# Router logits carried through the output projection, squares summed on ScalarE, and other pieces for the first tile copies

**Profiler page.** One profiled execution on the slowest core, in us unless ns is written; L12 is line 12 of the kernel. 1 busy time (PEld: TensorE's weight loads), 2 busy tenths in 40 slices (PEclk: granted clock), 3 DMA queues, 4 the chain that ended last, 5 costly groups with the idle time before them and its releaser, 6 DMA issues.

```text
span 496.3 us, 14455 instructions
## 1 busy us (share of the span) xinstructions
PE 415.3 (84%) x4569; PEld 363.0 (73%) x4570; DVE 305.6 (62%) x833; ACT 233.7 (47%) x504; POOL 259.5 (52%) x318
## 2 busy tenths in 40 slices
PE   1877068999988888888787898999999999999980
PEld 1544046787767666767566797999889999999980
DVE  4986048887787878787955554694445554545430
ACT  3786013566656464646453545443334444444430
POOL 5845112321455555545435567677666665655561
PEclk9999667999999999999979999999999999999995
DMA  8920344545565546466656423423354443333225
GB/s 223 250 82 26 71 103 84 83 90 82 81 118 88 119 69 114 80 118 189 190 164 194 124 39 55 58 47 61 61 75 61 55 57 48 49 42 47 21 27 180
DMA packets 74617, 46.24 MB, mean 93 GB/s; under 512 B 8502, under 2 KB 71320, under 8 KB 74392
## 3 DMA queue, kind: packets, MB, share of 16 engines
q1 hardware_dynamic: 58906, 34.84, 31.2%
q0 software_dynamic: 12272, 8.92, 13.7%
q10 hardware_dynamic: 3392, 1.88, 1.6%
HBM read 18.12 MB, written 14.20 MB: 65 GB/s over the span
## 4 chain that ended last, share of the span: by engine, by line
PE 52%; DMA 11%; DVE 11%; issue 8%; SPq 8%; ACT 4%; POOL 2%; POOLq 1%; ACTq 1%; DVEq 0%
PE ps_scores L1592 18%; PE ps_max_scores L1600 9%; DMA sums_scratch<-yt,xg 5%; SPq L241 5%; PE ps_max_scores L778 5%; PE ps_values L824 5%; PE ps_scores L810 3%; DVE rsplit L1061 3%; DMA mask_parts_scratch<-mpart 2%; PE ps_max_scores L760 2%; PE ps_scores L760 2%; ACT pT L972 1%; SPq L1540 1%; DMA ks<-mask_parts_scratch 1%; DMA bk_col<-in_L_xattn_bk_dram 1%
## 5 line engine op out<-in xcount | busy, mean ns | idle before, releaser
L1713 POOL DMA_INDIRECT sums_scratch<-yt,xg x71 | 114.9, 1618 | 67.2 <-DMA sums_scratch<-yt,xg 23.0
L1592 PE MATMUL ps_scores<-xgT,qs 128*128 128x128 f32 x1136 | 140.6, 277 | 4.9 <-ACT xgT L1638 3.9
L1592 PEld LDWEIGHTS ps_scores<-xgT,qs 128*128 128x128 f32 x1136 | 133.5, 193 | 6.4 <-ACT xgT L1638 4.5
L1061 DVE TENSOR_REDUCE rsplit<-ps_max_scores 128x4 f32<-128x512 f32 x128 | 85.3, 686 | 39.6 <-PE ps_max_scores L760 38.3
L1679 DVE TENSOR_TENSOR qs<-qs,ps_scores 128x512 f32<-128x512 f32 x71 | 48.8, 688 | 89.2 <-PE ps_scores L1592 71.5
L1287 POOL DMA_INDIRECT expert_rows_scratch<-xr,pos x64 | 67.0, 1047 | 25.3 <-issue 13.4
L1600 PE MATMUL ps_max_scores<-w_all,qs 128*128 x568 | 75.8, 276 | 2.6 <-ACT yt L1649 2.4
L972 ACT ACTIVATE pT<-ps_scores 128x1024 f32<-128x1024 f32 x64 | 65.1, 1019 | 18.5 <-PE ps_scores L760 18.5
L1600 PEld LDWEIGHTS ps_max_scores<-w_all,qs 128*128 128x128 f32 x568 | 69.0, 192 | 4.2 <-issue 3.9
L778 PE MATMUL ps_max_scores<-ks,qs 121*128 121x128 bf16 x512 | 52.0, 228 | 22.8 <-DMA ks<-mask_parts_scratch 16.6
L778 PEld LDWEIGHTS ps_max_scores<-ks,qs 121*128 121x128 bf16 x512 | 34.0, 102 | 39.7 <-issue 24.3
(11 more groups left out here) (187 smaller groups left out, 531.6 us busy)
## 6 DMA issues: line engine op xcount, KB each, us to landing
qs<-w_all SPq DMA_DIRECT2D x96, 64.0 KB
ks<-w_all SPq DMA_DIRECT2D x96, 64.0 KB
w_all<-in_L_ffn_w_dram SPq DMA_DIRECT2D x24, 256.0 KB
xg<-expert_rows_scratch SPq DMA_DIRECT2D x71, 65.0 KB, 1.8
xs<-in_x_dram SPq DMA_DIRECT2D x4, 512.0 KB, 5.7
sums_scratch<-xs SPq DMA_DIRECT2D x8, 256.0 KB, 4.6
sums_scratch<-yt,xg POOLq DMA_INDIRECT x71, 3.3
expert_rows_scratch<-fill SPq DMA_DIRECT2D x16, 65.0 KB
```

The costliest lines, as they stand in the source:

```text
L1061: nc.vector.tensor_reduce(rsplit[:, at.c % 2, 0, n * HB:(n + 1) * HB], ps1[:, n % 2].rearrange("p (h s) -> p h s", h=HB), AX.X, ALU.max).t ...
L1592: ins = nc.tensor.matmul(bank[u % 2][:, c * P:(c + 1) * P], w13[:, u % 2, n, c * P:(c + 1) * P], xgT[:], start=True, stop=True)
L1713: pool.indirect_dma_start(out=z_d, out_offset=bass.IndirectOffsetOnAxis(ap=xg_u[:, u, X_IDX:X_IDX + 1], axis=0), in_=yt[:, u % YRING], in_ ...
```

**Starting point.**

| what | us |
|---|---|
| time, median of 3 | 497.89 |
| the profiled execution's own time | 498.06 |
| its span | 496.3 |
| TensorE matmul busy | 415.3 (84%) |
| TensorE weight load busy | 363.0 (73%) |
| VectorE busy | 305.6 (62%) |
| ScalarE busy | 233.7 (47%) |
| GpSimd busy | 259.5 (52%) |

**Computes.**

```python
# B=32, S=128, D=128, H=16 heads of 8, E=8 experts, F=512, top 2
x = x + tanh(g_xattn) * xattn(layernorm(x), ctx, ctx, mask, wq, bq, wk, bk, wv, bv, wo, bo)
x = x + tanh(g_ffn) * ffn(layernorm(x), gate_w, w1, w3, w2)

# xattn: scores = Q K^T / sqrt(8) + mask + window mask (32 wide, 16 global tokens)
#        softmax(scores) @ V, then out @ wo + bo
# ffn:
logits = x @ gate_w                      # x is the layernorm of the residual stream
probs = softmax(logits); w, idx = top_k(probs, 2); w = w / w.sum(-1)
for i in range(E):
    wi = where(idx == i, w, 0).sum(-1)
    h = silu(x @ w1[i]) * (x @ w3[i])
    out += (h @ w2[i]) * wi
```

**Patch.**

1. The router weights, centred (`gate_w` less its column means), and a column of -1/D are multiplied into `wo` and `bo` once; the output projection then has 137 columns instead of 128, and the residual and the bias are added in all 137. Columns 128 to 135 of `xs` hold logits before the division by the standard deviation, column 136 the negated mean. Their starting values come from four small products per group in the first stage (`project_gates`) and a VectorE multiply (`take_gates`). The transposes of the normalised rows and the logits' products of the second stage go, with the copies of both.
2. Sums of squares come from one ScalarE activation per batch (`square`), in place of VectorE's `bn_stats` and `bn_aggr`.
3. TensorE puts the maxima's transpose (`turn_max`) and the ranks behind the first of the next batch's maximum banks; ScalarE copies the maxima after its second exponential; router steps of the last group come some tiles earlier in the third stage.
4. The tile copies are cut into other pieces: 33, 40, 33, 37 and 3 rows before; two of 32 rows, two of one row, and one of 7 or 4 rows per tile after, and the one of 3 rows.

```diff
-        STAY_ROWS = tuple(((WIN_AT[0], ROWS_W), (at, WIN_AT[1] + ROWS_W)) for at in (ROWS_K, ROWS_K + PARTS))
-        TILE_COPIES = 2 * 2 + 1
+        STAY_ROWS = tuple(tuple((at, at + QUART) for at in WIN_AT) + tuple((at + QUART, at + ROWS_W) for at in WIN_AT)
+                          + ((at, WIN_AT[1]),) for at in (ROWS_K, ROWS_K + PARTS))
+        TILE_COPIES = 2 * 5 + 1
...
+            def take_gates(g):
+                dve.wait_ge(gates_done, g + 1)
+                nc.vector.tensor_tensor(
+                    xs_all[:, g * GB:(g + 1) * GB, D:D + E], psy[:, 0:GB * E].rearrange("p (b e) -> p b e", e=E),
+                    std_x[:, g * GB:(g + 1) * GB].unsqueeze(2).to_broadcast([P, GB, E]), ALU.mult)\
+                    .then_inc(gates_taken, 1)
...
+            def turn_router():
+                pe.wait_ge(router_loaded, 16 * ROUTER)
+                pe.wait_ge(mean_ready, 2)
+                nc.tensor.matmul(psy[:, 0:E], ident[:], gate_sb[:], start=True, stop=False)
+                nc.tensor.matmul(psy[:, 0:E], minus_mean[:], gate_sb[:], start=False, stop=True)
+                nc.tensor.transpose(psy[:, P:2 * P], wo_x[:, 0:D], ident[:])
+                nc.tensor.transpose(psy[:, 2 * P:3 * P], bo_x[:, 0:D], ident[:]).then_inc(router_turned, 1)
+
+            def project_gates(g, u):
+                pe.wait_ge(router_ready, 2)
+                if not (isinstance(g, int) and g == 0):
+                    pe.wait_ge(gates_taken, g)
+                for j in range(GB):
+                    ins = nc.tensor.matmul(psy[:, j * E:(j + 1) * E], xnT[:, u, j * P:(j + 1) * P], gate_c[:, 0:E],
+                                           start=True, stop=True)
+                ins.then_inc(gates_done, 1)
...
-                nc.tensor.matmul(ps_y, attnT[:], w_sb["o"][:], start=True, stop=True).then_inc(out_done, 1)
-
-            def turn_rows(r):
-                pe.wait_ge(xr_ready, (r.g + 1) * GB)
-                for j in range(GB):
-                    ins = nc.tensor.transpose(psy[:, j * P:(j + 1) * P], xr[:, r.u, 0, j, 0:D], ident[:])
-                ins.then_inc(xr_turned, 1)
-
-            def logits(r):
-                pe.wait_ge(xrT_ready, r.g + 1)
-                for j in range(GB):
-                    ins = nc.tensor.matmul(ps_l[:, j * E:(j + 1) * E], xrT[:, j * P:(j + 1) * P], gate_sb[:],
-                                           start=True, stop=True)
-                ins.then_inc(logits_done, 1)
+                nc.tensor.matmul(ps_y, attnT[:], wo_x[:], start=True, stop=True).then_inc(out_done, 1)
...
+                if ahead.exists():
+                    score_max(ahead, range(0, 1))
+                if (r := route(at, 4)):
+                    bank_taken(ahead)
+                    ranks(r)
...
+                if ahead.exists():
+                    score_max(ahead, range(1, 2))
                 if at.plus(2).exists():
                     turn_max(at.plus(2))
-
-                if (r := route(last, 2)):
-                    logits(r)
-                if (r := route(at, 4)):
-                    ranks(r)
...
-                if ahead.exists():
-                    score_max(ahead, range(0, 2))
-                if (r := route(at, 2)):
...
-                    turn_rows(r)
...
+            def square(at):
+
+                if at.is_past(1):
+                    act.wait_ge(squared, at.b)
+                act.wait_ge(res_done, at.b + 1)
+                nc.scalar.activation(squares[:], xs[:, at.b], ACT.Square, bias=xs_all[:, at.b, X_MEAN:XE],
+                                     accum_out=var2[:, at.u, at.j:at.j + 1]).then_inc(squared, 1)
...
-            def statistics(at):
-                dve.wait_ge(res_done, at.b + 1)
-                stand_alone(dve)
-                nc.vector.bn_stats(st2[:, at.j], xs[:, at.b]).then_inc(r_stats, 1)
```

More of the change, by code:

```diff
@@ L70, in build @@
     X_IDX, X_GATE = D, D + 1
+    XE = D + E + 1
+    X_MEAN = XE - 1
     EARLY = NG - 3
@@ L109, in build @@
         rstd = sb_early("rstd", [P, B])
+        std_x = sb_early("std_x", [P, B])
         shift = sb_early("shift", [P, B])
@@ L120, in build @@
         yt = sb("yt", [P, YRING, D])
-        xrT = sb("xrT", [P, GT])
+        xgT = sb("xgT", [P, P])
+        tile_f = sb("tile_f", [P, NT])
+        tile_ef = sb("tile_ef", [P, NT])
+        tile_e = sb("tile_e", [P, NT], I32)
+        stays = sb("stays", [P, NT])
+        behind = sb("behind", [P, NT], I32)
+        tile_r = sb("tile_r", [P, NT], I32)
         assert E == NG and 2 * PARTS * GT * 2 == (2 * F + FC * D) * 4
@@ L143, in build @@
         minus_half = sb("minus_half", [P, GB])
-        xs = sb("xs", [P, B, D])
-        w_sb = {n: sb(f"w_{n}", [P, D]) for n in ("q", "k", "v", "o")}
+        xs_all = sb("xs", [P, B, XE])
+        xs = xs_all[:, :, 0:D]
+        w_sb = {n: sb(f"w_{n}", [P, D]) for n in ("q", "k", "v")}
+        wo_x = sb("wo_x", [P, XE])
+        bo_x = sb("bo_x", [P, XE])
+        gate_c = sb("gate_c", [P, E + 1])
+        minus_mean = sb("minus_mean", [P, P])
         w_by_dim = {n: sb(f"w_by_dim_{n}", [P, D]) for n in ("q", "k")}
@@ L152, in build @@
         bv_row = sb("bv_row", [P, D])
-        bo_row = sb("bo_row", [P, D])
+        oT = sb("oT", [P, 2 * P])
         gates = sb("gates", [P, 2])
@@ L212, in build @@
         var_stats = sem("var_stats")
+        mean_ready = sem("mean_ready")
+        router_loaded = sem("router_loaded")
+        router_turned = sem("router_turned")
+        router_ready = sem("router_ready")
+        gates_done = sem("gates_done")
+        gates_taken = sem("gates_taken")
         PROJ = 3 + 2
-        SMALL = 7
+        SMALL = 4
+        ROUTER = 3
         ctx_v = ctx_in.rearrange("b s d -> s b d")
@@ L345, in project_gpsimd @@
             window_rows(pool)
+            pool.memset(minus_mean[:], -1.0 / D).then_inc(mean_ready, 1)
+            pool.memset(gate_c[:, E:E + 1], -1.0 / D).then_inc(mean_ready, 1)
             pool.wait_ge(proj_loaded, 16 * PROJ)
@@ L453, in project_scalar @@
             copy_turned(0, 0)
+            act.wait_ge(router_turned, 1)
+            nc.scalar.copy(gate_c[:, 0:E], psy[:, 0:E]).then_inc(router_ready, 1)
+            nc.scalar.copy(oT[:], psy[:, P:3 * P]).then_inc(router_ready, 1)
             copy_turned(1, 1)
@@ L542, in project_vector, with turn @@
                     statistics(3)
-            return bias_v, split
+                take_gates(g)
+            nc.vector.tensor_scalar(xs_all[:, :, X_MEAN], mv[:, :, 0], -1.0, None, ALU.mult)
+            return bias_v, split, take_gates
         def project_tensor(pe):
-            def turn(g, u):
+            def turn(g, u, between=None):
                 if not (isinstance(g, int) and g == 0):
@@ L553, in turn @@
                 ins.then_inc(ctx_turned, 1)
+                if between:
+                    between()
                 pe.wait_ge(xn_written, (g + 1) * GB)
@@ L580, in project_tensor @@
                 project(g, g % 2)
+                project_gates(g, g % 2)
                 turn(g + 2, g % 2)
-            return project
+            return project, project_gates
         npT = sb("npT", [PARTS * H, 2, S], BF16)
-        oT = sb("oT", [P, 2 * P])
         rden = sb("rden", [P, H])
@@ L590, in build @@
         attnT = sb("attnT", [P, S])
-        st2 = sb("st2", [P, GB, 6])
-        mv2 = sb("mv2", [P, GB, 2])
+        squares = sb("squares", [P, D])
+        var2 = sb("var2", [P, 2, GB])
         rstd2 = sb("rstd2", [P, GB])
@@ L629, in build @@
         wait_passed = [sem(f"wait_passed{e}") for e in range(2)]
-        r_stats = sem("r_stats")
+        squared = sem("squared")
         r_pool = sem("r_pool")
@@ L634, in build @@
         xr_copied = sem("xr_copied")
[L635 to L639, removed]
         choice_step = sem("choice_step")
@@ L796, in turn_max @@
                     pe.wait_ge(res_done, at.b - 3)
+                elif at.known and at.b == 0:
+                    pe.wait_ge(router_ready, 4)
                 nc.tensor.transpose(ps_np, rsplit[:, at.c % 2].rearrange("p a h -> p (a h)"), ident[:])\
@@ L845, in project, with bank_taken @@
                 pe.wait_ge(attnT_ready, at.b + 1)
-                nc.tensor.matmul(ps_y, attnT[:], w_sb["o"][:], start=True, stop=True).then_inc(out_done, 1)
-            def turn_rows(r):
-                pe.wait_ge(xr_ready, (r.g + 1) * GB)
-                for j in range(GB):
-                    ins = nc.tensor.transpose(psy[:, j * P:(j + 1) * P], xr[:, r.u, 0, j, 0:D], ident[:])
-                ins.then_inc(xr_turned, 1)
-            def logits(r):
-                pe.wait_ge(xrT_ready, r.g + 1)
-                for j in range(GB):
-                    ins = nc.tensor.matmul(ps_l[:, j * E:(j + 1) * E], xrT[:, j * P:(j + 1) * P], gate_sb[:],
-                                           start=True, stop=True)
-                ins.then_inc(logits_done, 1)
```

(134 more changed lines are left out.)

40 lines of the change are left out of this document (12 added, 28 removed).

**Forecast.** The prediction took late queries and keys to starve TensorE in the first stage, and TensorE to be about nine tenths busy in attention. It summed 13 (16 - 3) + 3 + 11 = 27 us, so 471 us, 80% range 461 to 480.

**Outcome.** The edit saved 2.5% of the run time.

The changed kernel takes 485.4 us (median of 4 runs, 483.17 to 486.74), against 497.67 us for the kernel before on the same chip (4 runs). The ratio is 0.9752, 95% interval 0.9712 to 0.9792: 12.3 us faster, where 27 were predicted. The profiled execution after was the fastest of its four (483.17 us, span 481.4), that of before took 498.06 (span 496.3), so the two traces differ by 14.9 us. The ratios in this document are of fast runs alone, while the median of 498.54 us on the second chip of the experiments holds two slow runs among its 13.

A forecast was written before the change was run, and what follows sets the result against it.

The forecast's parts named there:

- the DMA engines' share of 0.06 between 36 and 48 us: First stage: read as one engine of sixteen carrying the 37-row copy alone; pieces of 32 rows should spread.
- 16 us of stopped TensorE: First stage: TensorE has no matmul between 48 and 64 us because the first half group of queries and keys arrives late.
- the new gate products: Ahead of the first maxima: about 1 us a group over six groups, some hidden, taken as 3 us of cost.
- the clock should stay up: Stretch after the idle time, at clock 0.68 with 15.1 us of TensorE work: without the pause, 3 us gained.
- six groups at 1.9 us: Attention: logits, transposes, idle time and part of the waits for maxima go, overlapping; 1.9 us a group, 11 us.
- the load of the weights would pin the last two: End of attention: in the last two groups the expert weights' load lasts about as long as attention, so six groups count.
- The third stage is bound by TensorE and stays; its earlier router steps give nothing.: Third stage: TensorE sets its time, so moving router steps earlier there adds nothing to the forecast gain.
- The prediction's case for a slower kernel: Copies still hold the queue, weights' load pins attention's end, gate products add 6 us: 503 us; slower by over 0.2%: 0.03.

**Why the prediction was right about the cause and wrong about the size.**

**The main cause of the measured 12.3 us is one tile copy of 37 rows.** With only that copy cut into 32 and 5 rows, and nothing else changed in the kernel before, the kernel took 484.69 us (498.54 us for the kernel before on that chip); with the new pieces of all copies and no router part 484.85 us (497.19 us before on that chip); the whole change took 485.4 us (497.67). The prediction read this from the DMA engines' share of 0.06 between 36 and 48 us, one engine of sixteen, under a stalled queue; with the one copy cut the share in that stretch is 0.62. The copy is 592 KB, and 26 GB/s moved in that stretch, so an estimate from these two gives it about 23 us on one engine. The Trainium skill, page "DMA: Bandwidth & Descriptors", section "Why a DMA increments its semaphore by 16 and not by 1", says that a copy is spread over the largest number of engines up to 16 that divides the slowest dimension of both its sides. By that rule 37 rows stay on one engine, while 32 rows use 16, 33 use 11 and 40 use 10. The trace and the one-copy run agree with it for 37; the copies of 33 and 40 rows stayed whole in that run and no stand was left.

**The start: 12.9 us measured where 16 were predicted.** The prediction had 16 us of stopped TensorE, less 3 us for the new gate products in the projection stage, plus 3 us because the clock should stay up without the pause. The first maxima started 11.6 us earlier (52.40 us, 64.02 before), against 13 in the sum. From there to the first output projection only 1.3 us more came, against the 3 of the clock. The granted clock did not stay up: it stood at half, the lower of its two levels (1.2 of 2.4 GHz), from about 61.7 to 68.6 us in the changed kernel, where the kernel before has it there from 52.3 to 69.4 us and again from 72.8 to 79.6 us. Over the stretch from 64 to 82.8 us the clock was 0.68 before and 0.88 after. The gate products were put at 3 us: with the new pieces of the copies alone the first output projection came at 72.98 us, 3.3 us ahead of the changed kernel's 76.24. Without the gate products the lead at that projection was 16.2 us with all the new pieces and 18.7 us with only the 37-row copy cut.

**The attention: about 1.4 us a group, not 1.9.** The prediction counted six groups at 1.9 us, 11 us in all. Over the six groups that follow the first output projection the kernel gained 8.3 us (131.8 us, 140.1 before). The 1.6 us of logits and transposes in a group did go, and so did the waits for the maxima and for the rows, 7.9 us in five groups or 1.6 a group. What the prediction left out is that the ranks were moved in between two banks of maxima: TensorE waited 4.6 us ahead of them and 7.2 us behind them in six groups, 2.0 us a group, of which about 0.4 was there before. This new wait is read from the two traces; no run took it away by itself.

**The weights' load, foreseen and real.** The prediction counted only six of eight groups, since the load of the weights would pin the last two. After six groups the lead was 21.2 us, at the last output projection in the attention 27.7, and at the first expert product 20.7: what the last two groups won was lost at the load of 24 weights, 38.5 us long, which SyncE issues behind the loads of the last half group and ahead of the first gather of rows. TensorE waited 8.0 us for these rows (1.2 before). With a third of the load (the loads of w3 and w2 left out) the first expert product came 6.95 us earlier and the time fell from 485.4 to 478.7 us. The place of the load is a choice of SyncE's program order: in the code expert g's weights go into the place of group g's queries and keys in `w_all` and wait for these to have been loaded, which for the early groups is long before. No run issued them earlier. From the first output projection to the first expert product the gain was 7.8 us, against the 11 us of the sum.

**The failed step: "The third stage is bound by TensorE and stays; its earlier router steps give nothing."** They gave less than nothing: the changed kernel lost 5.8 us there against the kernel before. VectorE's choice of experts for the last group was moved up from the seventh to the third tile of the stage, but GpSimd, whose deviations it needs, was made to compute them after its second send instead of ahead of the first. VectorE's waits in the changed kernel (243 to 285 us), and then in the one with the deviations back ahead of the sends (240 to 300 us):

```profile
DVE lg L1147 <- POOL rstd L1276: 11.1, 1, 11.1
```

```profile
DVE lg L1147 <- POOL rstd L1276: 2.2, 1, 2.2
```

GpSimd's timeline in the changed kernel (start us, us, line, operation, idle before) shows the order that does it, two sends and then the deviations:

```profile
264.06 1.62 POOL L1728 DMA_INDIRECT sums_scratch<-yt,xg  x1 [1.80 <-issue]
265.99 0.99 POOL L1309 DMA_INDIRECT expert_rows_scratch<-xr,pos  x1 [0.30 <-issue]
268.23 1.57 POOL L1728 DMA_INDIRECT sums_scratch<-yt,xg  x1 [1.26 <-DMA sums_scratch<-yt,xg]
270.11 0.98 POOL L1309 DMA_INDIRECT expert_rows_scratch<-xr,pos  x1 [0.30 <-issue]
271.11 0.23 POOL L1274 TENSOR_SCALAR rstd<-var 128x4 f32<-128x4 f32 x1
271.43 1.04 POOL L1276 TENSOR_TENSOR rstd<-rstd,minus_half 128x4 f32<-128x4 f32 x1
```

TensorE stood 8.69 us behind VectorE. The line is that of the changed kernel (240 to 290 us):

```profile
PE ps_max_scores L1615 <- DVE qs L1694: 9.1, 2, 8.7
```

The lead shrank by 5.8 us from the first expert product to the end (232.5 us, 226.7 before). With the deviations ahead of the first send this stretch took 228.6 us, 3.9 of the 5.8 us less, and the time fell from 485.4 to 480.3 us. The other 1.9 us are open: the stretch also varies between kernels without the late wait, from 226.7 to 231.6 us, while in the three that have it, it takes 232.5 to 235.5 us.

**The sum.** Predicted: 16 - 3 + 3 + 11 = 27 us. Measured in the traces: 12.9 at the first output projection, 7.8 up to the first expert product, -5.8 after it, together 14.9; by the medians 12.3. Of the 12.1 us that the traces fall short of 27, 5.8 are the third stage, 3.1 the start (1.4 in the pause and the gate products, 1.7 in the clock) and 3.2 the attention up to the first expert product; by the medians 2.6 us more are missing. The router part alone, on the old copies, is worth about 2 us (495.76 us, ratio 0.9959, interval 0.9927 to 0.9991). With the late wait and two thirds of the weights' load taken away the changed kernel took 474.15 us, so the gain of the attention is there and is handed back behind it. The prediction's case for a slower kernel, in which the queue still stands and the gate products add 6 us, was put at 503 us; 6 us on top of 497.89 are 504.

The pieces alone and the whole change are not told apart by their medians (484.85 and 485.4 us); that the router part adds something on the new copies is not shown.

**What to carry to other kernels.**

When a queue stands still while the DMA share reads one sixteenth, look for one copy whose row count has no divisor between 2 and 16 (here 37, which the rule cited above leaves on one engine), and cut that copy first: that one cut gave as much as the whole change here. Follow a gain in one stage to whatever is fixed in length behind it: a long load with a fixed place in an engine's program order takes back what the stage wins beside it (here 7 us). When a consumer is moved forward in one engine's program order, move its producer in the other engine's order by as much, or a fixed order turns an idle helper into the pace of the stage.

**What the runs showed of the hardware.**

With the old pieces the one copy of 37 rows held back issues that had nothing to do with it: SyncE issued four loads at about 0.7 us each and then stood for 17.54 us (14.66 us in the kernel with the router part and the old pieces), although the DMA share over most of that time, from 36 to 48 us, was 0.06. With that copy cut there was no stand.

A small VectorE instruction can last as long as a GpSimd one beside it. The difference of the two best router scores, 128x4 elements, is computed eight times in each kernel. In the changed kernel:

```profile
149.60 1.39 DVE L1162 TENSOR_TENSOR ed<-top 128x4 f32<-128x4 f32 x1
149.69 1.26 POOL L1261 TENSOR_TENSOR xs<-xs,bo_x 128x548 f32 x1
248.38 0.15 DVE L1162 TENSOR_TENSOR ed<-top 128x4 f32<-128x4 f32 x1
```

Seven of the sixteen last 1.32 to 1.67 us, and each of these runs beside GpSimd's addition of the bias (about 1.27 us) and ends 0.03 us after it; an eighth starts in the middle of such an addition, lasts 0.57 us and also ends 0.03 us after it. The other eight last 0.15 to 0.18 us, with no such addition beside them. All come right behind the index searches, so these are not what tells them apart. That the addition is what lengthens them is read from the two traces; no run moved it.
